# Three buffers for a transposed input, and U of graph k+2 behind both halves of the second layer's x1 W, in a two-layer graph network in split float32r

## The chip, the cores and the metric

One core of a Trainium2 chip runs the program. The metric is the device time of one execution in microseconds (us), median of several runs. TensorE is called PE here, VectorE DVE, ScalarE ACT, GpSimd POOL; SP only issues transfers.

## The reference

For each of 32 graphs with 256 nodes and 256 features, two layers, each followed by a residual and a layer norm:

```python
# layer 0 (x, A = adj)
Xw = X @ Wv + bv
e = leaky_relu(sj[:, None, :] + si[:, :, None] + ab[0], negative_slope=0.2)   # sj, si: Xw times two vectors
alpha = A * exp(e)
transition = alpha / (sum(alpha, axis=-1, keepdims=True) + 1e-12)
H = 0; Xk = X
for k in range(3):
    H = H + Xk @ Wk[k] + bk[k]
    Xk = einsum('bij,bjd->bid', transition, Xk)
x1 = layernorm(x + relu(H))
# layer 1
agg = einsum('bij,bjf->bif', adj, x1) / maximum(sum(adj), 1e-6)
out = layernorm(x1 + relu(concat([x1, agg]) @ W.T))
```

## The kernel before

All products are made in float32r with each operand split in a high and a low half, so that a product of two 256 x 256 matrices is 12 matmuls (two row blocks b, three pairs of halves, two depth blocks), through the helper at L935. The high half is a copy by ACT (`high`, L386), the low half is source minus high, by POOL (`low`, L269) or, where the source lies in PSUM, by DVE (`low`, L604).

The work on a graph c is these steps. U is x W2 with two score columns beside it (258 columns, into `u_ps`); its column sums give the scores, ACT makes exp of them into the other use of `u_ps`, and DVE multiplies with the transposed adjacency `at` to `et` (`edge_weights`, L701). VH is x times W1 and W0 (512 columns, into `vh_ps`). EU is `et` times U with row sums; DVE makes `row_inv` (L771, L773) and `v` from it (`inner_hop`, L780). EV is `et` times `v`, then the residual, statistics and normalisation give x1. x1 is transposed on PE (L943), and GO is x1 times both parts of the second layer's weights, 512 columns for each of its two row blocks, `go_product(c, 0)` and `go_product(c, 1)`; ACT copies one part to `xwx` and the high half of the other to `g_hi`, DVE makes `g_lo`. AG is the adjacency times G; DVE divides by the degree and adds (L653), makes `y2` (`second_sum`, L662, the rows call y1 and y2 both y), and POOL writes the result.

The order on each engine is written by hand. A loop of stages k = 3 to 28 works on graph k in the first layer and on k-2 and k-3 in the second; graphs 0 to 2 and the last three have their own lists before and behind it. PE's stage (L1053) is VH(k), EV(k-1), GO(k-2) block 0, a U, GO(k-2) block 1, EU(k), AG(k-2), transposition of x1(k-1). `SWITCH` is stage 5: up to it the U of a stage is that of graph k+1, from stage 6 on that of k+2, and stage 5 makes both.

x is loaded a second time in tiles (`xs`, two buffers, by SP at L179), which DVE transposes to `xt` (`transpose_x`, L735, two buffers, at the end of its stage: graph k+4, and in stage 3 both k+3 and k+4). ACT makes `xt_hi`, POOL `xt_lo` (three buffers each). `transpose_x(c)` waits for the semaphore `g_xt`, raised when POOL has made `xt_lo` of graph c-2, since this is the last reader of the buffer. POOL's stage makes `xt_lo` near its end: of k+2 in stages 3 and 4, of k+3 from stage 4 on (stage 4 makes two).

```python
                        dve.wait_ge(g_xt, done_tiled(c - 2))                  # L733, transpose_x
                if k < SWITCH:                                                # L336, POOL's stage
                    low_xt(k + 2)
                if k >= SWITCH - 1:
                    low_xt(k + 3)
```

`go_product` waits for `v_y2` of the graph before it (L1030), since `go_ps` is read by `second_sum`. `u_product` waits for `xt_lo` of its graph and for `edge_weights` (L956, L963); `ag_product` for both blocks of `g_lo` and for `at_lo` (L1036, L1037); `vh_product` for `v` of the graph before (L982); `eu_product` for `et_lo` (L996).

Of the kernel before, what the change touches and what calls it, by code (L numbers as in the profile page):

```python
# [5 lines left out]
def build(nc, x_in, adj_in, wv_in, bv_in, aw_in, ab_in, wk_in, bk_in, w1_in, out):  # L6
# [3 lines left out]
    GRAPHS, N, D = x_in.shape  # L10
    P = 128
    NB = N // P
    DB = D // P
# [5 lines left out]
    NATURAL = 2  # L19
# [4 lines left out]
    SWITCH = STEADY + 2  # L24
# [10 lines left out]
    def here(c):  # L35
        return 0 <= c < GRAPHS

    def done(c):
        return (c + 1)
# [4 lines left out]
    def landed(c, transfers=1):  # L44
        return 16 * transfers * (c // 2 + 1)
# [7 lines left out]
    def done_tiled(c):  # L53
        return (c - NATURAL + 1)

    ctx = ExitStack()
    with ctx:
        def sb(name, shape, dt=f32):
            return ctx.enter_context(nc.sbuf_tensor(name, shape, dt))

        def sem(name):
            return ctx.enter_context(nc.semaphore(name))
# [1 line left out]
        x = sb("x", [P, 2, NB, D])  # L64
        xs = sb("xs", [P, 2, DB, N // TILE, TILE])
        adjs = sb("adjs", [P, 2, NB, N // TILE, TILE])
        xt = sb("xt", [P, 2, DB, N])
        at = sb("at", [P, 4, NB, N])
        xt_hi, xt_lo = sb("xt_hi", [P, 3, DB, N], f32r), sb("xt_lo", [P, 3, DB, N], f32r)
        at_hi, at_lo = sb("at_hi", [P, 2, NB, N], f32r), sb("at_lo", [P, 2, NB, N], f32r)  # L70
# [81 lines left out]
        a_xt, a_at, a_u, a_z, a_exp, a_e = sem("a_xt"), sem("a_at"), sem("a_u"), sem("a_z"), sem("a_exp"), sem("a_e")  # L152
# [7 lines left out]
        g_xt, g_at, g_e, g_v, g_xw0 = sem("g_xt"), sem("g_at"), sem("g_e"), sem("g_v"), sem("g_xw0")  # L160
# [91 lines left out]
        def _(gp):  # L252
# [15 lines left out]
            def low(dst, src, hi, finished):  # L268
                nc.gpsimd.tensor_tensor(dst, src, hi.bitcast(f32), ALU.subtract).then_inc(finished, 1)  # L269
# [16 lines left out]
            def low_xt(c):  # L286
                if here(c):
                    gp.wait_ge(a_xt, done(c))
                    low(xt_lo[:, c % 3], xt[:, c % 2], xt_hi[:, c % 3], g_xt)

            def low_at(c):
                if here(c):
# [91 lines left out]
        def _(act):  # L384
            def high(dst, src, finished):
                nc.scalar.activation(dst, src, ACT.Copy).then_inc(finished, 1)  # L386
# [34 lines left out]
            def score_sums(c):  # L421

                if here(c):
                    act.wait_ge(p_u, done(c))
                    nc.scalar.activation(scores[:, c % 2].rearrange("p c b -> p b c"), u_ps[:, :, D:D + COLS], ACT.Identity,
                                         bias=score_half[:]).then_inc(a_scores, 1)
# [12 lines left out]
            def high_xt(c):  # L439
                if here(c):  # L440
                    act.wait_ge(v_xt, done_tiled(c))
                    if here(c - 3):
                        act.wait_ge(p_vh, done(c - 3))
                    high(xt_hi[:, c % 3], xt[:, c % 2], a_xt)

            def high_at(c):
                if here(c):
                    act.wait_ge(v_at, done(c))
                    if here(c - 2):
                        act.wait_ge(p_ag, done(c - 2))  # L450
                    high(at_hi[:, c % 2], at[:, c % 4], a_at)
# [28 lines left out]
            def high_u(c):  # L480
                if here(c):
                    act.wait_ge(p_u, done(c))
                    high(u_hi[:, c % 3, :, 0:D], u_ps[:, :, 0:D], a_u)
# [6 lines left out]
            def iteration(k):  # L490
                exponentials(k)
                high_at(k - 1)
                high_e(k)
                copy_xw(k)
                high_g(k - 2, 0)
                if k <= SWITCH:
                    score_sums(k + 1)
                    high_u(k + 1)
                else:
                    score_sums(k + 2)  # L500
                    high_u(k + 2)
                high_g(k - 2, 1)
                if k == SWITCH:
                    score_sums(k + 2)
                    high_u(k + 2)
                normalise_first(k - 1)
                if k < SWITCH:
                    high_xt(k + 2)
                if k >= SWITCH - 1:
                    high_xt(k + 3)  # L510
                high_v(k)
                high_x1(k - 1)
# [89 lines left out]
        def _(dve):  # L602
# [126 lines left out]

            def transpose_x(c):  # L730
                if here(c):
                    if here(c - 2 - NATURAL):
                        dve.wait_ge(g_xt, done_tiled(c - 2))  # L733
                    dve.wait_ge(s_xs[c % 2], landed(c - NATURAL, TRANSFERS))
                    nc.vector.transpose(xt[:, c % 2].rearrange("p d n -> p (d n)"),  # L735
                                        xs[:, c % 2].rearrange("p d q b -> p (d q b)")).then_inc(v_xt, 1)

            def transpose_adj(c):
# [24 lines left out]
            def low_u(c):  # L763
                if here(c):
                    dve.wait_ge(a_u, done(c))
                    low(u_lo[:, c % 3, :, 0:D], u_ps[:, :, 0:D], u_hi[:, c % 3, :, 0:D], v_u)
# [17 lines left out]
            def iteration(k):  # L784
                degree_inverse(k - 3)
                aggregate(k - 3)
                low_x1(k - 2)
                second_sum(k - 3)
                edge_weights(k)
                second_statistics(k - 3)  # L790
                hops(k - 1)
                first_sum(k - 1)
                first_statistics(k - 1)
                low_g(k - 2, 0)
                transpose_adj(k + 2)
                if k <= SWITCH:
                    low_u(k + 1)
                else:
                    low_u(k + 2)
                low_g(k - 2, 1)  # L800
                if k == SWITCH:
                    low_u(k + 2)
                row_inverse(k)
                inner_hop(k)
                if k == STEADY:
                    transpose_x(k + 3)
                transpose_x(k + 4)
# [120 lines left out]
        def _(pe):  # L928
# [22 lines left out]
            def u_product(c):  # L951
                if here(c):
                    if c < NATURAL:
                        pe.wait_ge(v_first, done(c))
                    else:
                        pe.wait_ge(g_xt, done_tiled(c))  # L956
                    if c < BY_DMA:
                        if here(c - 1):
                            pe.wait_ge(v_e, done(c - 1))
                    elif c == BY_DMA:  # L960
                        pe.wait_ge(v_u, done(c - 1))
                    else:
                        pe.wait_ge(v_e, done(c - 2))  # L963
                    for b in range(NB):
                        last = product(u_ps[:, b, 0:D + COLS], (xt_hi[:, c % 3], xt_lo[:, c % 3]), (w2_hi, w2_lo), b)
                    last.then_inc(p_u, 1)
# [21 lines left out]
            def eu_product(c):  # L988
                if here(c):
                    pe.wait_ge(a_xw, done(c))  # L990
                    if c < DVE_LOW:
                        pe.wait_ge(v_elo, done(c))
                    elif c >= LAST - 1:
                        pe.wait_ge(v_elo, DVE_LOW + c - (LAST - 2))
                    else:
                        pe.wait_ge(g_e, done(c - DVE_LOW))  # L996
                    for b in range(NB):
                        last = product(vh_ps[:, b, 0:D + ONES], (et_hi[:, c % 2], et_lo[:, c % 2]),
                                       (u_hi[:, c % 3], u_lo[:, c % 3]), b)
                    last.then_inc(p_eu, 1)  # L1000
# [22 lines left out]
            def go_product(c, b):  # L1023
                if here(c):
                    if c == LAST - 1:
                        pe.wait_ge(v_e, done(LAST))
                    elif c == LAST:
                        pe.wait_ge(v_v, done(LAST))
                    elif here(c - 1):
                        pe.wait_ge(v_y2, done(c - 1))  # L1030
                    pe.wait_ge(v_x1t, done(c))
                    product(go_bank(c)[:, b], (x1t_hi, x1t_lo), (wax_hi, wax_lo), b).then_inc(p_g, 1)
# [20 lines left out]
            def iteration(k):  # L1053
                vh_product(k)
                ev_product(k - 1)
                go_product(k - 2, 0)
                u_product(k + 1 if k <= SWITCH else k + 2)
                go_product(k - 2, 1)
                eu_product(k)
                if k < SWITCH:  # L1060
                    broadcast_si(k + 1)
                if k == SWITCH:
                    u_product(k + 2)
                ag_product(k - 2)
                transpose_x1(k - 1)
                if k == SWITCH:
                    broadcast_si(k + 1)
# [99 lines left out]
```

## Time and profile before

| | |
|---|---|
| time, median of 3 runs | 419.56 us (418.92 to 420.36) |
| time of the profiled execution | 420.05 us |
| its span | 418.3 us |
| PE busy | 399.2 us (95%) |
| PE weight loads busy | 354.7 us (85%) |
| DVE busy | 335.4 us (80%) |
| POOL busy | 305.5 us (73%) |
| ACT busy | 270.4 us (65%) |
| granted PE clock, mean | 0.992 |

What lies between the span and the execution's time (1.75 us) is outside the engines' work. Busy shares are those of the whole span; the stages of the loop begin at 42.29 us (stage 3), 54.31 (4), 69.56 (5), 88.8 (6), 100.63 (7) and so on, and the loop ends at 362.44. PE's matmuls overlap, so that its busy time says when it had work in flight and not at which pace.

### The profile page before, as it was taken

What the parts mean: (1) busy time and instruction counts of PE and PEld (TensorE: products, weight loads), DVE (VectorE), ACT (ScalarE), POOL (GpSimd) and SP (SyncE); (2) the same over time, 40 slices, a digit from 0 to 9 for tenths busy, and PEclk for the clock granted to TensorE, in tenths of its full rate; (3) what the DMA queues carried; (4) which work ended last, traced back from release to release, by engine and by line L of the source; (5) the groups of instructions that cost most, each with busy time, mean ns of one, the idle gap of its engine ahead of it and who ended that gap; (6) DMA issues with size and microseconds to landing.
All of it is one profiled execution on the core that took longest, in us unless ns stands there. A gap on an engine that the chain in (4) does not pass through costs nothing.

```text
span 418.3 us, 8083 instructions
## 1 busy us (share of the span) xinstructions
PE 399.2 (95%) x2479; PEld 354.7 (85%) x2479; DVE 335.4 (80%) x894; ACT 270.4 (65%) x553; POOL 305.5 (73%) x487
## 2 busy tenths in 40 slices
PE   8999979799999999999999999999999999999982
PEld 5788868689999889898998898989988999888772
DVE  4587855878888898888888988888888888787885
ACT  3667647367666767776667677766676777666541
POOL 1245867668888888888888888888888888877463
PEclk9999999899999999999999999999999999999998
DMA  7756353235455454545444545544454533211002
GB/s 182 140 94 114 82 93 81 51 70 114 86 90 113 103 111 89 114 87 115 80 104 105 107 92 111 104 99 97 85 107 106 93 86 91 62 52 38 26 27 75
DMA packets 157120, 38.44 MB, mean 92 GB/s; under 512 B 136211, under 2 KB 156820, under 8 KB 157078
## 3 DMA queue, kind: packets, MB, share of 16 engines
q1 hardware_dynamic: 156656, 37.67, 43.7%
q8 instruction: 20, 0.33, 0.4%
q14 instruction: 22, 0.18, 0.2%
q10 hardware_dynamic: 422, 0.27, 0.2%
HBM read 29.50 MB, written 8.41 MB: 91 GB/s over the span
## 4 chain that ended last, share of the span: by engine, by line
PE 80%; POOL 6%; issue 5%; POOLq 4%; ACT 3%; DVE 2%; DVEq 0%
PE vh_ps L935 27%; PE go_ps L935 27%; PE u_ps L935 11%; PE e_ps L935 9%; PE ta_ps L943 3%; POOLq L277 2%; POOL xw L310 2%; POOLq L275 1%; POOL res L326 1%; POOL v_lo L269 1%; POOL xt_lo L269 1%; PE vh_ps L977 1%; PE go_ps L949 1%; ACT x L476 1%; DVE et L701 0%
## 5 line engine op out<-in xcount | busy, mean ns | idle before, releaser
L458 ACT ACTIVATE xwx<-go_ps 128x256 f32<-128x256 f32 x60 | 23.0, 384 | 48.8 <-PE go_ps L935 48.6
L269 POOL TENSOR_TENSOR v_lo<-v,v_hi 128x512 fp32r<-128x512 f32 x30 | 38.9, 1296 | 19.6 <-ACT v_hi L386 19.6
L276 POOL TENSOR_TENSOR ln_rstd<-ln_var,minus_half 128x2 f32<-128x2 f32 x63 | 44.3, 703 | 8.9
L632 DVE BATCH_NORM_STATS2 bn<-y 128x6 f32<-128x256 f32 x126 | 47.1, 416 | 1.0
L310 POOL TENSOR_TENSOR xw<-xw,bias 128x512 f32<-128x512 f32 x32 | 41.6, 1299 | 3.6 <-ACT xw L419 3.6
L935 PE MATMUL go_ps<-wax_lo,x1t_hi 128*128 128x512 f32 x120 | 38.4, 402 | 5.8 <-DVE y L662 5.7
L935 PE MATMUL vh_ps<-w_lo,xt_hi 128*128 128x512 f32 x128 | 43.3, 420 | 0.3 <-DVE v L780 0.3
L269 POOL TENSOR_TENSOR xt_lo<-xt,xt_hi 128x512 fp32r<-128x512 f32 x30 | 39.0, 1302 | 4.8 <-ACT xt_hi L386 4.8
L269 POOL TENSOR_TENSOR et_lo<-et,et_hi 128x512 fp32r<-128x512 f32 x28 | 36.6, 1308 | 8.0 <-ACT et_hi L386 8.0
L269 POOL TENSOR_TENSOR at_lo<-at,at_hi 128x512 fp32r<-128x512 f32 x31 | 40.1, 1295 | 1.8 <-ACT at_hi L386 1.8
L935 PE MATMUL vh_ps<-w_hi,xt_hi 128*128 128x512 f32 x128 | 40.0, 393 | 0.0
L935 PE MATMUL vh_ps<-w_hi,xt_lo 128*128 128x512 f32 x128 | 40.0, 393 | 0.0
L273 POOL TENSOR_TENSOR ln_shift<-mv,minus_one 128x2 f32<-128x2 f32 x63 | 12.7, 201 | 35.9 <-DVE mv L635 35.9
L476 ACT ACTIVATE x<-y,ln_shift,ln_rstd 128x256 f32<-128x256 f32 x64 | 34.9, 598 | 6.0 <-POOL ln_shift L278 5.9
L709 DVE SCALAR_TENSOR_TENSOR e_ps<-e_ps,row_inv,xw 128x256 f32<-128x256 f32 x64 | 28.2, 487 | 12.9 <-PE e_ps L935 12.6
L935 PE MATMUL go_ps<-wax_hi,x1t_lo 128*128 128x512 f32 x120 | 38.1, 399 | 0.0
L935 PE MATMUL go_ps<-wax_hi,x1t_hi 128*128 128x512 f32 x120 | 38.0, 398 | 0.0
L326 POOL TENSOR_SCALAR res<-y,ln_rstd,ln_shift 128x256 f32<-128x256 f32 x62 | 33.8, 555 | 5.5 <-issue 5.5
L604 DVE TENSOR_TENSOR g_lo<-go_ps,g_hi 128x256 fp32r<-128x256 f32 x60 | 24.4, 408 | 13.9 <-ACT g_hi L386 13.9
L386 ACT ACTIVATE v_hi<-v 128x512 fp32r<-128x512 f32 x32 | 20.1, 630 | 21.1 <-DVE v L780 21.1
L419 ACT ACTIVATE xw<-vh_ps 128x1024 f32<-128x1024 f32 x32 | 32.3, 1010 | 0.4 <-PE vh_ps L935 0.3
L386 ACT ACTIVATE et_hi<-et 128x512 fp32r<-128x512 f32 x32 | 20.2, 632 | 18.2 <-DVE et L701 18.0
(142 smaller groups left out, 1217.5 us busy)
## 6 DMA issues: line engine op xcount, KB each, us to landing
x<-in_x SPq DMA_DIRECT2D x32, 256.0 KB, 2.7
adjs<-in_adj SPq DMA_DIRECT2D x128, 64.0 KB, 3.2
result<-res SPq DMA_DIRECT2D x31, 256.0 KB, 3.0
xs<-in_x SPq DMA_DIRECT2D x120, 64.0 KB, 2.8
si_all<-si_rows SPq DMA_DIRECT2D x25, 128.0 KB, 4.0
wk<-in_L_gnn_Wk SPq DMA_DIRECT2D x3, 256.0 KB, 6.1
wcat<-in_L_gnn_W SPq DMA_DIRECT2D x1, 512.0 KB, 4.4
si_rows<-scores SPq DMA_DIRECT2D x25, 1.0 KB, 4.1
```

The source lines that it names most:

```text
L269: nc.gpsimd.tensor_tensor(dst, src, hi.bitcast(f32), ALU.subtract).then_inc(finished, 1)
L276: nc.gpsimd.tensor_tensor(ln_rstd[:, layer], ln_var[:, layer], minus_half[:], ALU.pow)
L310: nc.gpsimd.tensor_tensor(xw[:, c % 2, :, D:2 * D], xw[:, c % 2, :, D:2 * D], bias[:, None, :].broadcast_to([P, NB, D]), ALU.add).then_inc ...
L326: last = nc.gpsimd.tensor_scalar(res[:, c % 2, b], y2[:, b], ln_rstd[:, 1, b:b + 1], ln_shift[:, 1, b:b + 1], ALU.mult, ALU.add)
L386: nc.scalar.activation(dst, src, ACT.Copy).then_inc(finished, 1)
L419: nc.scalar.activation(xw[:, c % 2], vh_ps[:], ACT.Copy).then_inc(a_xw, 1)
L458: nc.scalar.activation(xwx[:, c % 2, b], go_bank(c)[:, b, D:2 * D], ACT.Copy)
L476: last = nc.scalar.activation(x1[:, c % 4, b], y1[:, b], ACT.Identity, bias=ln_shift[:, 0, b:b + 1], scale=ln_rstd[:, 0, b:b + 1])
L604: nc.vector.tensor_tensor(dst, src, hi.bitcast(f32), ALU.subtract).then_inc(finished, 1)
L632: nc.vector.bn_stats(bn[:, b], y[:, b])
L709: nc.vector.scalar_tensor_tensor(e_ps[:, b], e_ps[:, b], row_inv[:, b:b + 1], xw[:, c % 2, b, D:2 * D], ALU.mult, ALU.add).then_inc(v_h, 1)
L935: last = nc.tensor.matmul(dst, lh[:, kb, rows], rh[:, kb], start=first, stop=True, skip_group_check=True)
```

## The change

`xt` gets a third buffer, and `transpose_x(c)` waits for `xt_lo` of c-3 in place of c-2. From stage 6 on, PE makes U of graph k+2 behind both blocks of GO(k-2), not between them; ACT takes the scores and `u_hi` behind both blocks' `xwx` and `g_hi`, and DVE makes `u_lo` behind both blocks of `g_lo`. Stages up to 5 keep their order.

```diff
-        xt = sb("xt", [P, 2, DB, N])
+        xt = sb("xt", [P, 3, DB, N])
...
-                    low(xt_lo[:, c % 3], xt[:, c % 2], xt_hi[:, c % 3], g_xt)
+                    low(xt_lo[:, c % 3], xt[:, c % 3], xt_hi[:, c % 3], g_xt)
...
                 if k <= SWITCH:
                     score_sums(k + 1)
                     high_u(k + 1)
-                else:
-                    score_sums(k + 2)
-                    high_u(k + 2)
                 high_g(k - 2, 1)
-                if k == SWITCH:
+                if k >= SWITCH:
                     score_sums(k + 2)
                     high_u(k + 2)
...
-                    if here(c - 2 - NATURAL):
-                        dve.wait_ge(g_xt, done_tiled(c - 2))
+                    if here(c - 3 - NATURAL):
+                        dve.wait_ge(g_xt, done_tiled(c - 3))
...
                 if k <= SWITCH:
                     low_u(k + 1)
-                else:
-                    low_u(k + 2)
                 low_g(k - 2, 1)
-                if k == SWITCH:
+                if k >= SWITCH:
                     low_u(k + 2)
...
                 go_product(k - 2, 0)
-                u_product(k + 1 if k <= SWITCH else k + 2)
+                if k <= SWITCH:
+                    u_product(k + 1)
                 go_product(k - 2, 1)
+                if k > SWITCH:
+                    u_product(k + 2)
                 eu_product(k)
```

DVE's list in a stage from 6 on, from the statistics of the first layer to `v`. Before:

```order
L635 BN_AGGR mv1<-bn1 128x2 x2
L604 TENSOR_TENSOR g_lo<-go_ps,g_hi 128x256
L743 STREAM_TRANSPOSE at<-adjs 128x512
L604 TENSOR_TENSOR u_lo<-u_ps,u_hi 128x2x256
L604 TENSOR_TENSOR g_lo<-go_ps,g_hi 128x256
L771 TENSOR_SCALAR row_inv<-vh_ps 128x2
L773 RECIPROCAL row_inv<-row_inv 128x2
L780 SCALAR_TENSOR_TENSOR v<-vh_ps,row_inv,xw 128x256 x2
```

and in the changed kernel, whose line numbers from L496 on are lower by up to 5:

```order
L632 BN_AGGR mv1<-bn1 128x2 x2
L601 TENSOR_TENSOR g_lo<-go_ps,g_hi 128x256
L740 STREAM_TRANSPOSE at<-adjs 128x512
L601 TENSOR_TENSOR g_lo<-go_ps,g_hi 128x256
L601 TENSOR_TENSOR u_lo<-u_ps,u_hi 128x2x256
L768 TENSOR_SCALAR row_inv<-vh_ps 128x2
L770 RECIPROCAL row_inv<-row_inv 128x2
L777 SCALAR_TENSOR_TENSOR v<-vh_ps,row_inv,xw 128x256 x2
```

The second block's `g_lo` has moved ahead of `u_lo`, and `u_lo` now stands right in front of `row_inv`.

PE's list in the same stages, from GO block 0 to the start of EU (w2, xt: U; wax, x1t: GO). Before:

```order
L935 MATMUL go_ps<-wax_lo,x1t_hi 128x512 [waits v_x1t,v_y2]
...
L935 MATMUL go_ps<-wax_hi,x1t_lo 128x512 x2
L935 MATMUL go_ps<-wax_hi,x1t_hi 128x512 x2
L935 MATMUL u_ps<-w2_lo,xt_hi 128x258 [waits v_e,g_xt]
...
L935 MATMUL u_ps<-w2_hi,xt_lo 128x258 x2
L935 MATMUL u_ps<-w2_hi,xt_hi 128x258 x2
...
L935 MATMUL go_ps<-wax_lo,x1t_hi 128x512 [waits v_x1t,v_y2]
...
L935 MATMUL vh_ps<-u_lo,et_hi 128x258 [waits g_e,a_xw]
```

and in the changed kernel:

```order
L930 MATMUL go_ps<-wax_lo,x1t_hi 128x512 [waits v_x1t,v_y2]
...
L930 MATMUL go_ps<-wax_hi,x1t_lo 128x512 x2
L930 MATMUL go_ps<-wax_hi,x1t_hi 128x512 x2
L930 MATMUL go_ps<-wax_lo,x1t_hi 128x512 [waits v_x1t,v_y2]
...
L930 MATMUL u_ps<-w2_lo,xt_hi 128x258 [waits v_e,g_xt]
...
L930 MATMUL u_ps<-w2_hi,xt_lo 128x258 x2
L930 MATMUL u_ps<-w2_hi,xt_hi 128x258 x2
...
L930 MATMUL vh_ps<-u_lo,et_hi 128x258 [waits g_e,a_xw]
```

The twelve matmuls of U stand behind the six of GO block 1; the number of instructions and what each waits for are the same on every engine, but for the buffer wait of `transpose_x`.

## Rows read from the trace of the kernel before

**Rows 1.** Waits of PE over the span: total us, times, longest.
```profile
PE go_ps L935 <- DVE y L662: 5.7, 2, 3.0
```
**Rows 2.** Windows: stages 3 and 4, a part of 5, stages 7 to 28.
```profile
core 0: us, PE busy (x) PEld busy (x) DVE busy (x) ACT busy (x) POOL busy (x), PEclk, DMA share, GB/s
42.29:54.31 12.02, 12.02 (x82) 10.95 (x80) 10.10 (x28) 8.22 (x18) 9.84 (x15) 1.00 0.40 82
54.31:69.56 15.25, 12.56 (x82) 11.03 (x80) 9.97 (x28) 8.30 (x19) 9.38 (x15) 1.00 0.40 81
...
77.00:80.80 3.80, 3.78 (x13) 3.23 (x14) 3.55 (x10) 2.20 (x4) 1.28 (x1) 0.55 0.26 41
...
100.63:362.44 261.81, 261.81 (x1676) 237.40 (x1674) 222.23 (x595) 183.33 (x375) 216.61 (x330) 1.00 0.48 98
```
**Rows 3.** Timeline, stage 4: start us, us, engine, instruction [idle before <-releaser].
```profile
54.49 5.83 SPq L179 DMA_DIRECT2D xs<-in_x  x6
...
58.33 0.71 DVE L735 STREAM_TRANSPOSE xt<-xs 128x512 f32<-128x512 f32 x1 [3.96 <-POOL xt_lo L269]
...
61.45 0.73 PE L935 MATMUL go_ps<-wax_lo,x1t_hi 128*128 128x512 f32 x2 [2.69 <-DVE y L662]
```
**Rows 4.** Timeline, stage 5.
```profile
72.57 2.52 POOL L269 TENSOR_TENSOR xt_lo<-xt,xt_hi 128x512 fp32r<-128x512 f32 x2
...
73.61 0.40 PE L935 MATMUL e_ps<-v_hi,et_hi 128*128 128x256 f32 x2
...
73.91 0.71 DVE L735 STREAM_TRANSPOSE xt<-xs 128x512 f32<-128x512 f32 x1 [5.20 <-POOL xt_lo L269]
...
77.02 1.01 PE L935 MATMUL go_ps<-wax_lo,x1t_hi 128*128 128x512 f32 x2 [3.01 <-DVE y L662]
...
81.49 0.62 PE L935 MATMUL go_ps<-wax_lo,x1t_hi 128*128 128x512 f32 x2
```
**Rows 5.** Timeline, a stage of the steady loop (it begins at 195.82).
```profile
200.11 0.64 PE L935 MATMUL go_ps<-wax_lo,x1t_hi 128*128 128x512 f32 x2
...
201.13 1.33 POOL L269 TENSOR_TENSOR et_lo<-et,et_hi 128x512 fp32r<-128x512 f32 x1
...
202.96 0.63 PE L935 MATMUL go_ps<-wax_lo,x1t_hi 128*128 128x512 f32 x2
...
204.36 0.40 PE L935 MATMUL vh_ps<-u_lo,et_hi 128*128 128x258 f32 x2
...
205.25 0.42 DVE L604 TENSOR_TENSOR g_lo<-go_ps,g_hi 128x256 fp32r<-128x256 f32 x1 [0.54 <-ACT g_hi L386]
...
205.56 0.40 PE L935 MATMUL vh_ps<-u_hi,et_hi 128*128 128x258 f32 x2
205.79 0.30 PEld L935 LDWEIGHTS go_ps<-g_lo,at_hi 128*128 128x128 f32 x2
205.83 0.48 PE L935 MATMUL go_ps<-g_lo,at_hi 128*128 128x258 f32 x2
206.00 0.16 DVE L771 TENSOR_SCALAR row_inv<-vh_ps 128x2 f32<-128x2 f32 x1 [0.32 <-PE vh_ps L935]
...
206.14 0.40 PE L935 MATMUL go_ps<-g_hi,at_lo 128*128 128x258 f32 x2
...
206.40 0.88 DVE L780 SCALAR_TENSOR_TENSOR v<-vh_ps,row_inv,xw 128x256 f32<-128x256 f32 x2
...
207.72 0.71 PE L935 MATMUL vh_ps<-w_lo,xt_hi 128*128 128x512 f32 x2
```
**Rows 6.** Groups by form, PE, 100.63 to 362.44: count, busy us, mean ns.
```profile
L935 PE MATMUL go_ps<-g_lo,at_hi 128*128 128x258 f32 x88 | 19.5, 302 | 0.0
...
L935 PE MATMUL go_ps<-g_hi,at_lo 128*128 128x258 f32 x88 | 17.8, 284 | 0.0
```
**Rows 7.** Timeline, stage 5, where AG and `u_lo` follow U directly.
```profile
85.80 0.40 PE L935 MATMUL go_ps<-g_lo,at_hi 128*128 128x258 f32 x2
...
86.78 0.69 DVE L604 TENSOR_TENSOR u_lo<-u_ps,u_hi 128x512 fp32r<-128x512 f32 x1 [2.58 <-ACT u_hi L386]
87.39 0.15 DVE L771 TENSOR_SCALAR row_inv<-vh_ps 128x2 f32<-128x2 f32 x1
```

More of the change, by code:

```diff
@@ L443, in high_xt @@
                         act.wait_ge(p_vh, done(c - 3))
-                    high(xt_hi[:, c % 3], xt[:, c % 2], a_xt)
+                    high(xt_hi[:, c % 3], xt[:, c % 3], a_xt)
             def high_at(c):
@@ L731, in transpose_x @@
                 if here(c):
-                    if here(c - 2 - NATURAL):
-                        dve.wait_ge(g_xt, done_tiled(c - 2))
+                    if here(c - 3 - NATURAL):
+                        dve.wait_ge(g_xt, done_tiled(c - 3))
                     dve.wait_ge(s_xs[c % 2], landed(c - NATURAL, TRANSFERS))
-                    nc.vector.transpose(xt[:, c % 2].rearrange("p d n -> p (d n)"),
+                    nc.vector.transpose(xt[:, c % 3].rearrange("p d n -> p (d n)"),
                                         xs[:, c % 2].rearrange("p d q b -> p (d q b)")).then_inc(v_xt, 1)
```

## The prediction
> **What bounds the kernel now.** I read the waits of PE first, since PE is the busiest engine: its one large wait is for DVE's `y2`, twice, 5.7 us together [rows 1]. The windows then say where that is. Stage 3 takes 12.02 us and PE is busy in all of them; stage 4 has the same PE list and takes 15.25 us, with PE busy in 12.56; in a part of stage 5 PE is busy but the granted clock is 0.55, half speed; and from stage 7 to 28 PE is busy in all of 261.81 us, which is 22 stages of 11.90 us [rows 2]. So the steady loop is bound by PE, and the time that can be had in whole microseconds lies in stages 4 and 5.
>
> The timeline of those stages shows what PE waits for. DVE stood idle for 3.96 us in front of a transposition of x, until POOL had made an `xt_lo`; everything that DVE had queued behind it came late, `y2` of the second layer among it, and PE stood 2.69 us in front of GO [rows 3]. This is `transpose_x(7)`, the second of the two at the end of stage 3, which needs the buffer of graph 5; POOL makes `xt_lo` of graph 5 only near the end of its own stage 3. In stage 5 it is `transpose_x(8)` and `xt_lo` of graph 6: DVE idle for 5.20 us, PE for 3.01 us [rows 4]. From stage 5 on POOL is a graph further ahead, and no later transposition waits. When PE comes back in stage 5 it is slow: GO block 0 and U take 77.02 to 81.49, 4.47 us [rows 4], while the same 18 matmuls take 200.11 to 202.96, 2.85 us, in the steady loop [rows 5]. The granted clock is 0.55 there [rows 2], the lower of the levels 1.2 and 2.4 GHz for nearly all of the window, and PE had been idle before it fell. After the 2.69 us of stage 4 it stayed at 1.00 [rows 2].
>
> In the steady loop there is one small loss that busy time hides. DVE's `g_lo` of block 1 ends at 205.67, and the weights of AG that are made of it load at 205.79, 0.23 us after the last pair of EU's matmuls began, hence with no lead on the matmul at 205.83 [rows 5]. Where the operand was long there, in stage 5 behind U, AG's first pair begins at 85.80 with a duration of 0.40 [rows 7], in the loop it has 0.48 and the pair behind it comes 0.31 us later [rows 5], where EU's pairs come 0.24 us apart (1.20 us from 204.36 to 205.56 for five of them). Over 22 stages the matmuls on `g_lo` average 302 ns against 284 for the next form [rows 6].
>
> **The change part by part.**
> *Third buffer, stage 4.* `transpose_x(7)` now needs `xt_lo` of graph 4, made before the loop. DVE was free 3.96 us ahead of 58.33, at 54.37. PE was released 3.12 us after the transposition began (58.33 to 61.45), so it would be released at about 57.5; it needs GO at 58.76 (61.45 less 2.69). That leaves 1.3 us of slack, and the wait goes whole. What is late next is nothing: `et` too comes inside its place of a normal stage. Stage 4 then takes what stage 3 takes with the same list: 15.25 - 12.02 = **3.23 us**, which includes 0.5 us of small delays that followed from the late DVE.
>
> *Third buffer, stage 5.* `transpose_x(8)` needs `xt_lo` of graph 5, which POOL makes in stage 3 and ends about when the first stall ended (58.33). The 5.20 us of DVE go, more than the 3.01 us that PE lost. EV's last pair begins at 73.61, so GO could begin 0.24 us later, at 73.85, and its block 1 by the steady pace 2.85 us after that, at 76.70, in place of 81.49: **4.79 us**, of which about 3.1 are the wait and 1.6 the low clock and the slow restart. The rest of stage 5 (two U's, the wait of the x1 transposition) stays.
>
> *The load of the tiles.* The wait could pass to `xs`. The load for graph 8 is issued from 54.49, six issues taking 5.83 us, of which it has the first four [rows 3]; the transposition would start at about 66, near the end of a stage 4 of 12.02 us. Some 8 us are left for the data to land. It costs nothing.
>
> *The move of U, 23 stages (6 to 28).* PE's work is the same; GO block 1 begins and ends 1.45 us earlier (12 matmuls at 0.12 us), so `g_hi` and `g_lo` of block 1 come more than 1 us earlier and AG's weights load ahead. It gives back 0.03 us at the first matmul (205.83 against 205.56 + 0.24) and 0.07 at the next pair (0.31 against 0.24), or by the means four matmuls at 18 ns, 0.07, plus the 0.03. 23 x 0.10 = **2.3 us**. Bounds: nothing, if the late weight load is not the wait, and 0.15 a stage, 3.5 us, if the pair behind profits too; I take 0.10, since rows 5 and rows 6 agree on it. The Trainium skill (Perfetto Trace Analysis, Identifying the Most-Contended Engine) says that PE's matmul busy share is no good measure of how close it is to its limit. Read by busy time alone, 261.81 of 261.81, this term would be 0 and the sum 8.0; by the starts it is 2.3, and the trace agrees with the page.
>
> *What comes later through it.* U ends 1.4 us later. ACT's scores and `u_hi` and DVE's `u_lo` follow; `u_lo` now stands in front of `row_inv`, which PE's next VH waits for through `v`. Rows 7 have just this order: `row_inv` 1.59 us after U's last place on PE is over (85.80 to 87.39). Behind EU, `row_inv` starts 1.64 us after EU begins (204.36 to 206.00). U now ends where EU begins, so `u_lo` is over about 0.05 us before `row_inv` may start; it costs nothing, but barely. If it slips, there is a second cover: `v` ends at 207.28 and VH begins at 207.72 [rows 5], 0.44 us, and 0.34 once AG is 0.10 shorter. ACT's normalisation of x1 starts a few tenths later, and PE reads it only behind AG. On SP, `store_si(k+2)` comes 1.4 us later, and behind it the adjacency tiles of k+4, a store, the spread of the scores and the tiles of k+6; all are read a stage (11.9 us) or two later. `exp` of the next graph waits for `u_lo`, but runs only behind the start of the next VH (207.72), with `u_lo` over before `row_inv` (206.00) [rows 5]. All of it is priced at nothing.
>
> *Third buffer in the steady loop.* No transposition waits there, so nothing.
>
> **Sum.** 3.23 + 4.79 + 2.3 = 10.3 us against the profiled execution, 420.05 us (span 418.3), gives 409.7. The profiled execution lies 0.5 us above the median of 419.56, so the median of the changed kernel is forecast at **409.3 us**.
>
> **Rivals.**
> (a) *AG gains nothing*: the late load is fixed cost, or something else ends there just after `g_lo`. Gain 8.0, time 411.5. Against it: rows 7, where the same product starts without the delay. Chance 0.18.
> (b) *The clock was not low in the runs that were timed.* What rows 2 and 4 show is one execution: a wait of 2.69 us with the clock kept, and one of 3.01 us with the clock lost, so near each other that another execution may keep both or lose both. If the timed ones kept it, the low clock's 1.6 us is not there to be won: 419.56 - 8.7 = 410.9. The Trainium skill (TensorE: Matmul & The Clock Gate, Part 1: The HAM clock gate) says that the gate works on a window that runs freely of the kernel's start, so that the moment of a change differs from run to run; by that rule, 410.9 for some runs. Nothing in one trace speaks against it. Chance 0.08.
> (c) *POOL takes DVE's place in stage 5.* POOL makes two `xt_lo` in stage 4, 2.52 us where it usually spends 1.3 [rows 4], so `et_lo` of the next stage comes 1.26 us later. In the steady loop it ends at 202.46 and EU begins at 204.36 [rows 5], 1.9 us: 0.6 are left, so I expect no wait. If POOL is another subtraction (1.3 us) behind, PE loses 0.7, and two 2.0: 410 to 411.3. Chance 0.08.
> (d) *Slower: `u_lo` holds up `v`.* The one place is DVE's queue, `u_lo` in front of `row_inv` in 23 stages. If `u_lo` is x later than rows 7 say, each stage costs x - 0.39 us (0.05 and 0.34 of cover). It eats the 8.0 us of stages 4 and 5 from x = 0.74, and the kernel is slower by 0.3% (1.26 us) from x = 0.80, some 421. For it: the cover is thin, and ACT now has four copies of GO and the scores in front of `u_hi`. Against it: GO ends 1.45 us before U does, and in rows 7 `u_hi` followed U without delay. Chance 0.03.
> (e) *The change doesn't do what it says*: another wait holds the same transpositions, on tiles or on `xt_hi`'s reader, and PE waits as before: 417 to 419.6. Chance 0.03.
>
> **How the numbers follow.** The forecast with all three terms has 0.60, and its own range is 408.4 to 410.3. The range over the cases reaches down to 407.9 (the upper bound of the third term) and up to 412.0, past (a), (b) and (c), with half a microsecond for the spread of the medians; (d), (e) and the tails, about 0.1, are left out. A measurement here can tell about 0.3%, 1.26 us, from no change. (a), (b), (c) and the forecast are all faster by much more: 0.94; (e) is shared, with 0.03 for no change; (d) is 0.03 for slower.
>
> **What would show it.** In the changed profile the waits of PE should have no row for `y2` in the loop; stage 4 should take 12.0 us and stage 5 14.4; no window there should have a clock under 1.00; DVE should not wait for `xt_lo`. The steady stages should take 11.80 us, the matmuls on `g_lo` average 284 ns, and their weights load 0.1 us ahead of them. DVE's idle time in front of `g_lo` (0.54 a stage) should reappear in front of `u_lo`, waiting for `u_hi`, and that in front of `row_inv` should vanish. If stages 4 and 5 keep a wait, the first two terms are wrong; if the steady stage stays at 11.90, the third; if it grows, (d) is at work.

## The result, and the profile after

The changed kernel takes 409.99 us (median of 4 runs, 409.01 to 410.64), the kernel before 419.9 us in the same comparison; the ratio is 0.9765, 95% interval 0.9738 to 0.9792. The forecast was 409.3 us, in 407.9 to 412.0. The profiled execution took 410.01 us, its span is 408.2 us, 10.1 less than before.

The windows of the changed kernel, cut at the starts of VH: stages 3, 4, 5 and 6, stages 7 to 28, and what lies behind the loop.

```profile
core 0: us, PE busy (x) PEld busy (x) DVE busy (x) ACT busy (x) POOL busy (x), PEclk, DMA share, GB/s
42.70:54.71 12.01, 12.01 (x81) 10.94 (x79) 10.11 (x29) 8.23 (x18) 9.86 (x15) 1.00 0.38 81
54.71:66.74 12.03, 12.03 (x81) 10.96 (x80) 10.70 (x30) 8.76 (x19) 9.86 (x15) 1.00 0.54 109
66.74:81.10 14.36, 13.90 (x93) 12.42 (x91) 10.20 (x29) 8.47 (x20) 11.05 (x16) 1.00 0.30 64
81.10:92.92 11.82, 11.82 (x77) 10.73 (x77) 10.35 (x28) 8.39 (x18) 9.87 (x15) 1.00 0.53 105
92.92:352.25 259.33, 259.33 (x1676) 235.68 (x1674) 221.58 (x595) 182.07 (x375) 216.74 (x330) 1.00 0.50 99
352.25:408.20 55.95, 45.66 (x271) 38.44 (x269) 42.88 (x120) 27.49 (x58) 33.29 (x60) 0.95 0.19 48
```

Stages 5 and 6 of the kernel before, cut in the same way (VH of stage 6 begins there at 88.70):

```profile
69.56:88.70 19.14, 15.67 (x93) 13.71 (x91) 10.85 (x29) 8.66 (x20) 11.51 (x17) 0.91 0.24 52
88.70:100.63 11.93, 11.93 (x77) 10.80 (x77) 10.50 (x28) 8.50 (x18) 9.84 (x15) 1.00 0.53 109
```

Against these and [rows 2]: stage 4 has gone from 15.25 to 12.03 us (3.22 less, forecast 3.23), stage 5 from 19.14 to 14.36 (4.78 less, forecast 4.79) and stage 6 from 11.93 to 11.82 (0.11 less, forecast 0.10). No stage of the loop has a clock under 1.00. Stages 7 to 28 have gone from 261.81 to 259.33, 2.48 less, 11.90 to 11.79 a stage, with the same busy share: all of it. Behind the loop 55.86 us (362.44 to 418.3) became 55.95, and stage 4 begins 0.40 later. The sum, -3.22 - 4.78 - 0.11 - 2.48 + 0.09 + 0.40, is the 10.1 us between the spans.

PE's longest waits now are these; the row of [rows 1] is gone.

```profile
PE ta_ps L938 <- ACT x L476: 2.9, 5, 0.8
PE go_ps L944 <- POOL ident L259: 1.6, 1, 1.6
```

The timeline of stages 4 and 5, with the rows that answer to [rows 3, 4]:

```profile
54.07 1.29 DVE L732 STREAM_TRANSPOSE xt<-xs 128x512 f32<-128x512 f32 x2
...
57.03 0.68 DVE L659 SCALAR_TENSOR_TENSOR y<-go_ps,x 128x512 f32<-128x512 f32 x1
57.41 1.30 POOL L269 TENSOR_TENSOR xt_lo<-xt,xt_hi 128x512 fp32r<-128x512 f32 x1
...
59.01 0.64 PE L930 MATMUL go_ps<-wax_lo,x1t_hi 128*128 128x512 f32 x2
...
66.08 0.70 DVE L732 STREAM_TRANSPOSE xt<-xs 128x512 f32<-128x512 f32 x1
...
69.43 2.56 POOL L269 TENSOR_TENSOR xt_lo<-xt,xt_hi 128x512 fp32r<-128x512 f32 x2
...
71.03 0.64 PE L930 MATMUL go_ps<-wax_lo,x1t_hi 128*128 128x512 f32 x2
```

The two transpositions of stage 3 run back to back (x2 at 54.07), ahead of the `xt_lo` at 57.41 that the second used to wait for, and the one of stage 4 at 66.08 runs 3.3 us ahead of the pair of `xt_lo` at 69.43. `y2` ends at 57.71 and GO begins at 59.01, 1.3 us of slack, as worked out.

A steady stage (it begins at 199.01), for [rows 5]:

```profile
207.25 0.39 DVE L601 TENSOR_TENSOR g_lo<-go_ps,g_hi 128x256 fp32r<-128x256 f32 x1
...
207.56 0.40 PE L930 MATMUL vh_ps<-u_lo,et_hi 128*128 128x258 f32 x2
...
208.54 0.69 DVE L601 TENSOR_TENSOR u_lo<-u_ps,u_hi 128x512 fp32r<-128x512 f32 x1 [0.90 <-ACT u_hi L386]
...
208.88 0.31 PEld L930 LDWEIGHTS go_ps<-g_lo,at_hi 128*128 128x128 f32 x2
209.00 0.40 PE L930 MATMUL go_ps<-g_lo,at_hi 128*128 128x258 f32 x2
...
209.20 0.16 DVE L768 TENSOR_SCALAR row_inv<-vh_ps 128x2 f32<-128x2 f32 x1
209.24 0.40 PE L930 MATMUL go_ps<-g_hi,at_lo 128*128 128x258 f32 x2
...
209.60 0.88 DVE L777 SCALAR_TENSOR_TENSOR v<-vh_ps,row_inv,xw 128x256 f32<-128x256 f32 x2
...
210.81 0.71 PE L930 MATMUL vh_ps<-w_lo,xt_hi 128*128 128x512 f32 x2
```

`g_lo` of block 1 ends at 207.64, and AG's weights load at 208.88, 0.12 us ahead of their matmul, where they had 0.04. AG's pairs follow at 0.24 us from the first. DVE's idle time stands in front of `u_lo`. `row_inv` begins 1.64 us after EU, unchanged, and `v` ends at 210.48, 0.33 us before VH. The groups by form, 92.92 to 352.25, for [rows 6]: the difference between the two forms is gone.

```profile
L930 PE MATMUL go_ps<-g_hi,at_lo 128*128 128x258 f32 x88 | 17.7, 283 | 0.0
L930 PE MATMUL go_ps<-g_lo,at_hi 128*128 128x258 f32 x88 | 17.7, 283 | 0.0
```

### The profile page after: what moved, and what is told of

Read it like the earlier page. It is cut to its first block, busy times and chain, and to the rows that moved or that the text cites. A ratio compares the mean times of both kernels' runs of the same rounds, so it can differ in the third digit from the quotient of the medians.

```text
span 408.2 us, 8082 instructions
## 1 busy us (share of the span) xinstructions
PE 394.6 (97%) x2479; PEld 351.9 (86%) x2479; DVE 334.7 (82%) x894; ACT 269.3 (66%) x553; POOL 305.9 (75%) x487
## 4 chain that ended last, share of the span: by engine, by line
PE 85%; issue 4%; POOL 3%; POOLq 3%; ACT 3%; DVE 1%; DVEq 0%
PE vh_ps L930 30%; PE go_ps L930 29%; PE u_ps L930 11%; PE e_ps L930 10%; PE ta_ps L938 4%; POOLq L277 1%; POOLq L275 1%; POOL xw L310 1%; POOL res L326 1%; PE vh_ps L972 1%; PE go_ps L944 1%; ACT x L476 1%; ACT xw L419 0%; ACT z L409 0%; DVE et L698 0%
## 5 line engine op out<-in xcount | busy, mean ns | idle before, releaser
L601 DVE TENSOR_TENSOR u_lo<-u_ps,u_hi 128x512 fp32r<-128x512 f32 x32 | 22.0, 687 | 25.1 <-ACT u_hi L386 25.1
L706 DVE SCALAR_TENSOR_TENSOR e_ps<-e_ps,row_inv,xw 128x256 f32<-128x256 f32 x64 | 28.3, 488 | 10.6 <-PE e_ps L930 10.4
L930 PEld LDWEIGHTS vh_ps<-w_hi,xt_lo 128*128 128x128 f32 x128 | 24.3, 190 | 5.8
```

Source lines behind the costliest of these rows:

```text
L601: nc.vector.tensor_tensor(dst, src, hi.bitcast(f32), ALU.subtract).then_inc(finished, 1)
L706: nc.vector.scalar_tensor_tensor(e_ps[:, b], e_ps[:, b], row_inv[:, b:b + 1], xw[:, c % 2, b, D:2 * D], ALU.mult, ALU.add).then_inc(v_h, 1)
L930: last = nc.tensor.matmul(dst, lh[:, kb, rows], rh[:, kb], start=first, stop=True, skip_group_check=True)
```

## The experiments

The kernel before, run beside them, had medians of 419.56 us (e1 to e4), 419.71 (e5 to e8) and 419.64 (e9 to e12).

### The two parts apart

e1 has the buffer alone:

```diff
-        xt = sb("xt", [P, 2, DB, N])
+        xt = sb("xt", [P, 3, DB, N])
...
+                    if here(c - 3 - NATURAL):
+                        dve.wait_ge(g_xt, done_tiled(c - 3))
```

The new buffer's index, `c % 3`, goes with it in three more lines.

> The kernel before with the third xt buffer and its wait on c-3 alone; U stays between the GO blocks. My theory (both stalls of DVE go, the gains of the two parts add): 8.0 us faster than before, about 411.9 us; stage 4 12.0 us, stage 5 14.4, steady stages still 11.90, PE's wait for y2 gone. Rival (the move of U makes the larger part, or the parts help each other): less than 7 us faster.

Measured: 411.56 us, ratio 0.9812 (0.9792 to 0.9832), 8.0 less. In its trace stages 4 and 5 take as long as in the changed kernel, stages 7 to 28 keep 11.90 us, and the wait for `y2` is gone.

e2 has the new order alone, with the buffer's lines as before.

> The changed order of PE, ACT and DVE from stage 6 on, with two xt buffers and the old wait. My theory: 2.3 to 2.6 us faster than before, about 417.4 us; stages 4 and 5 keep 15.25 and 19.2 us, steady stages 11.79. Rival (AG's late start is a fixed cost and the 11.79 came from the buffer): no change, 419.9 us, steady 11.90.

Measured: 416.41 us, ratio 0.9933 (0.991 to 0.9955), 3.1 less. Its stages 7 to 28 take 259.33 us, just as in the changed kernel, and PE's first wait is that of the kernel before:

```profile
PE go_ps L930 <- DVE y L659: 5.7, 2, 3.0
```

So the two parts are independent, and by the stages they add: the buffer takes 8.0 us out of stages 4 and 5, the order 2.6 us out of stages 6 to 28. The medians, 8.0 and 3.1 less, sum to 11.1 where both together gave 9.9 (and 10.4 in e9, below); the intervals of e1 and e2 reach some 0.9 us to either side, which leaves room for that.

### Which stall makes what, and the clock

e3 and e4 give one of the two waits back in the changed kernel (7 in e3, 8 in e4):

```diff
-                        dve.wait_ge(g_xt, done_tiled(c - 3))
+                        dve.wait_ge(g_xt, done_tiled(c - 2 if c == 7 else c - 3))
```

> The changed kernel, but transpose_x(7) alone waits for xt_lo of graph 5 as before; transpose_x(8) keeps the new wait. My theory: the stall of stage 4 comes back alone, 3.2 us slower than the changed kernel, about 413.2 us, granted clock 1.00 in stage 4 and 5. Rival (the two stalls are one, the second follows from the first): both come back, or none.

> The changed kernel, but transpose_x(8) alone waits for xt_lo of graph 6 as before. My theory: PE waits about 2.9 us in stage 5 and, if the clock then falls as before, GO block 0 and U run at half pace: 4.6 us slower than the changed kernel, about 414.6. Rival (the low clock needed the stall of stage 4 as well, or hangs on chance): 2.9 us slower, about 412.9, with clock 1.00; if it hangs on chance, some runs at one and some at the other.

Measured: e3 413.46 us (412.95 to 415.56), e4 413.39 us (413.01 to 414.23), where 413.2 and 414.6 were expected. In the profiled executions each stall came back alone. The windows of e3, stage 4, and then of e4, stage 5 up to its wait's end and behind it:

```profile
54.48:69.71 15.23, 12.56 (x81) 11.04 (x80) 10.73 (x30) 8.31 (x19) 9.37 (x15) 1.00 0.41 82
```
```profile
65.64:72.70 7.06, 4.45 (x27) 3.73 (x25) 2.98 (x8) 2.58 (x6) 6.25 (x5) 0.97 0.25 60
72.70:76.50 3.80, 3.73 (x14) 3.16 (x15) 3.55 (x11) 2.20 (x4) 1.28 (x1) 0.61 0.28 44
```

The wait of PE in each, e3 first:

```profile
61.60 0.73 PE L930 MATMUL go_ps<-wax_lo,x1t_hi 128*128 128x512 f32 x2 [2.67 <-DVE y L659]
```
```profile
72.77 1.22 PE L930 MATMUL go_ps<-wax_lo,x1t_hi 128*128 128x512 f32 x2 [2.67 <-DVE y L659]
```

e3's stage 4 takes 3.2 us more than that of the changed kernel. e4's stages 5 and 6 take 4.3 us more (4.6 expected): 2.67 of wait, and 1.6 with the clock down, at 0.61 behind the wait and already 0.97 up to 72.70, so that it fell while PE was still waiting.

The two waits are equally long, and only one of them lost the clock, so the length of the wait does not decide. In the profiles the clock goes with the stage: in stage 4 it was kept in all three profiled executions that have the wait (the kernel before and e2 with 2.69 us, e3 with 2.67), in stage 5 it was lost in all three (the kernel before 3.01 us, e2 3.02, e4 2.67). What sets the two stages apart is open. The Trainium skill (TensorE: Matmul & The Clock Gate, Part 1: The HAM clock gate) says that the moment at which the clock changes differs from run to run, as the gate's window isn't tied to the kernel's start. The profiled executions neither show that nor rule it out, since the wait of a stage ended alike each time.

For the executions without a profile only the mean clock is on record, and it holds something else as well. Behind PE's last matmul, where PE has nothing left to do, the granted clock falls in every profile; how long it is low there differs from one execution to the next. The last 7.2 us of the changed kernel, and of e9, which is the same kernel again:

```profile
401.00:408.20 7.20, 0.00 (x0) 0.00 (x0) 3.48 (x12) 0.00 (x0) 3.19 (x8) 0.61 0.21 73
```
```profile
400.40:407.60 7.20, 0.00 (x0) 0.00 (x0) 3.40 (x12) 0.00 (x0) 3.09 (x8) 0.77 0.21 73
```

The clock was at 1.00 in all the rest of both, so that this alone gives the one a mean clock of 0.993 and the other 0.996. e3's profiled execution has 0.993 and took 412.95 us; its three others have 0.990, 0.990 and 0.986 and took 413.25, 413.68 and 415.56. The end of the kernel hardly accounts for so much low clock, so some of them may have lost it in stage 4 too, but where it was low is not recorded.

### What AG's start waited for

e5 leaves ACT and DVE in the old order and moves U on PE only:

```diff
                     high_u(k + 1)
+                else:
+                    score_sums(k + 2)
+                    high_u(k + 2)
                 high_g(k - 2, 1)
-                if k >= SWITCH:
+                if k == SWITCH:
...
                     low_u(k + 1)
+                else:
+                    low_u(k + 2)
                 low_g(k - 2, 1)
-                if k >= SWITCH:
+                if k == SWITCH:
```

> The changed kernel with the new order on PE alone: ACT and DVE from stage 6 on take scores, u_hi and u_lo between the two blocks of g_hi and g_lo, as before. My theory (AG starts when g_lo of block 1 is there): g_lo of block 1 then comes after u_lo, about 2.0 us after EU begins in place of 0.1 us, AG waits some 0.8 us a stage, 23 stages, about 19 us slower than the changed kernel, 429 us, steady stages 12.6. Rival (the gain came from two GO blocks side by side on PE): stays near 410.

Measured: 426.58 us, ratio 1.0169 (1.0132 to 1.0206), with stages of 12.58 us (12.6 expected; the 429 us expected for the whole were 2.4 too many). Rows of a steady stage:

```profile
202.59 0.69 DVE L604 TENSOR_TENSOR u_lo<-u_ps,u_hi 128x512 fp32r<-128x512 f32 x1 [1.21 <-ACT u_hi L386]
203.19 0.41 DVE L604 TENSOR_TENSOR g_lo<-go_ps,g_hi 128x256 fp32r<-128x256 f32 x1
203.72 0.30 PEld L935 LDWEIGHTS go_ps<-g_lo,at_hi 128*128 128x128 f32 x2 [0.73 <-issue]
203.75 0.48 PE L935 MATMUL go_ps<-g_lo,at_hi 128*128 128x258 f32 x2 [0.55 <-DVE g_lo L604]
```

The weights load 0.12 us after `g_lo` ends at 203.60, the same lag as in [rows 5] (205.67 and 205.79), so there too AG waited for this operand. Two GO blocks side by side on PE, which the rival held for the gain, are here as well, and the kernel is slower than before: the halves must move with the products.

e6 keeps the new order everywhere and holds up `g_lo` of block 1 with two spare transpositions:

```diff
+                if k > SWITCH:
+                    for i in range(2):
+                        nc.vector.transpose(dose[:, i], wk[:, 0].rearrange("p d n -> p (d n)"))
                 low_g(k - 2, 1)
```

> The changed kernel with two spare transpositions on DVE (0.62 us each by their starts) in front of g_lo of block 1, from stage 6 on; their output isn't used. My theory: g_lo of block 1 ends about 1.24 us later, 0.12 us before AG's weights should load, so AG's start is late again as in the kernel before: stage 11.88 to 11.92, 2.3 to 3 us slower than the changed kernel, the matmuls on g_lo at 300 ns. Rival (the order of products on PE made the gain): 11.79 a stage and 284 ns.

Measured: 411.09 us, 11.85 us a stage, 0.065 more than in the changed kernel where 0.09 to 0.13 was expected, and for the matmuls on `g_lo`, in the groups by form from 92.47 to 353.23:

```profile
L934 PE MATMUL go_ps<-g_lo,at_hi 128*128 128x258 f32 x88 | 18.9, 297 | 0.0
```

The timeline of one of its stages:

```profile
207.68 0.40 PE L934 MATMUL vh_ps<-u_lo,et_hi 128*128 128x258 f32 x2
...
208.56 0.39 DVE L602 TENSOR_TENSOR g_lo<-go_ps,g_hi 128x256 fp32r<-128x256 f32 x1
...
209.07 0.30 PEld L934 LDWEIGHTS go_ps<-g_lo,at_hi 128*128 128x128 f32 x2
209.12 0.46 PE L934 MATMUL go_ps<-g_lo,at_hi 128*128 128x258 f32 x2
```

`g_lo` ends at 208.95 and the load comes 0.12 us later, as in the other cases; AG starts 1.44 us after EU, which is on time, and only the pair behind it is late. So `g_lo` was a few hundredths less late than in the kernel before, and the cost about half. The direction is that of the theory; the size was missed. Another way to have `g_lo` sooner, `g_hi` ahead of `xwx` on ACT without any other move, wasn't tried, so what it would give is open.

### How thin the cover on DVE is

e7 and e8 put a spare transposition between `u_lo` and `row_inv`:

```diff
                     low_u(k + 2)
+                if k > SWITCH:
+                    nc.vector.transpose(dose[:, 0:256], ...)      # e8: 512
```

> The changed kernel with one spare transposition of 128x256 on DVE between u_lo and row_inv, from stage 6 on, about 0.35 us; its output isn't used. My theory (first cover 0.05, second 0.33 us before VH begins): 0 to 0.1 us a stage, 0 to 2 us slower than 410. Rival (no second cover, each delay of row_inv counts whole): 0.35 x 23, 8 us slower.

> The same with 128x512, 0.62 us. My theory: 0.62 less 0.33 to 0.25 of cover, 0.29 to 0.37 us a stage, 7 to 9 us slower than 410. Rival (each delay counts whole): 14 us; rival (DVE has idle time enough to hide it): nothing.

Measured: e7 410.27 us with stages of 11.82; e8 415.79 us with stages of 12.08. Rows of e8:

```profile
210.25 0.69 DVE L602 TENSOR_TENSOR u_lo<-u_ps,u_hi 128x512 fp32r<-128x512 f32 x1 [0.58 <-ACT u_hi L387]
...
210.86 0.70 DVE L800 STREAM_TRANSPOSE dose<-wk 128x512 f32<-128x512 f32 x1
...
211.49 0.12 DVE L769 TENSOR_SCALAR row_inv<-vh_ps 128x2 f32<-128x2 f32 x1
...
211.84 0.88 DVE L778 SCALAR_TENSOR_TENSOR v<-vh_ps,row_inv,xw 128x256 f32<-128x256 f32 x2
...
212.77 0.30 PEld L933 LDWEIGHTS vh_ps<-w_lo,xt_hi 128*128 128x128 f32 x2 [0.25 <-DVE v L778]
```

The 0.63 us from 210.86 to 211.49 cost 0.29 a stage, and 0.36 us, measured in the same way in e7, cost 0.03: the time between `v` and VH, 0.33 us in the changed kernel, hid the rest. Rival (d) of the prediction is a real mechanism, with 0.33 us of cover and not the 0.39 that it was given, and the change stays inside it. e8's time is 5.8 us over the 409.99, under the 7 to 9 expected for the whole; its stage is where it was expected.

### The changed kernel again, and two more moves

> The changed kernel once more, as the measure for the next run on the same chip. 409.9 us; the parts of the gain again 3.2 us in stage 4, 4.8 in stage 5, 2.5 in the steady loop.

Measured: 409.24 us, ratio 0.975 (0.9725 to 0.9775), with the same stages: 12.03 us in stage 4 and 11.79 in the loop.

e10 adds two moves to it, one in stage 5 and one in the first list behind the loop, where DVE's and ACT's halves move with PE's:

```diff
+                if k == SWITCH:
+                    normalise_first(k - 1)
                 if k >= SWITCH:
                     score_sums(k + 2)
                     high_u(k + 2)
-                normalise_first(k - 1)
+                if k != SWITCH:
+                    normalise_first(k - 1)
...
             ev_product(LAST - 3)
+            go_product(LAST - 4, 1)
             u_product(LAST)
-            go_product(LAST - 4, 1)
```

> The changed kernel with two more moves: in stage 5 ACT normalises x1 in front of the scores and u_hi of graph 7, and in the first list behind the loop U stands behind both GO blocks too, with its copies. My theory: in stage 5 ACT is idle for 2.25 us ahead of those scores and the wait of the x1 transposition (0.5 us) goes, 14.4 us; in the list behind the loop AG is 0.5 us shorter, but the transposition of x1 waits for ACT there (0.4 us now), which waits for POOL, so that most of it is lost. Together 0.5 to 1.0 us faster than the changed kernel. Rival (later waits take it back): no difference.

Measured: 409.11 us (408.68 to 409.87), 0.1 less than e9, which can't be told from none. The rival holds, and its rows say where each gain went:

```profile
80.17 0.73 PE L933 MATMUL vh_ps<-w_lo,xt_hi 128*128 128x512 f32 x2 [0.65 <-DVE v L780]
...
363.54 0.63 PE L941 MATMUL ta_ps<-ident,x 128*128 128x128 f32 x4 [0.63 <-ACT x L476]
```

In stage 5 the x1 transposition came in time, but VH of graph 6 then waited for `v`, 0.65 us, since `u_lo` of graph 7 stands in front of `row_inv` there and its U ends late; stage 5 took 14.36 us, exactly as without the move. Behind the loop AG was over sooner, and the x1 transposition waited 0.63 us for ACT (0.42 in the changed kernel), which waited for POOL.

### POOL behind in stage 5

```diff
+                if k == SWITCH - 1:
+                    for i in range(1):      # e12: 2
+                        nc.gpsimd.tensor_tensor(dose[:, i], wk[:, 0], wk[:, 1], ALU.subtract)
```

> The changed kernel with one spare POOL subtraction (1.3 us, output not used) at the end of its stage 4, the backlog of rival (c). By the trace, et_lo of stage 5 ends 0.8 us before EU: PE waits about 0.5 us once, 410.5 us. Rival (POOL's order gives more room than that): nothing.

> The same with two (2.6 us): PE waits about 1.8 us in stage 5 in front of EU, 411.7 us, with the clock at 1.00 as the wait is short. Rival (it costs more, since the low clock comes with it): over 413.

Measured: 409.96 and 411.19 us, 0.7 and 1.95 over e9. PE waited in front of EU of stage 5; the row of e11, and that of e12:

```profile
75.79 0.48 PE L934 MATMUL vh_ps<-u_lo,et_hi 128*128 128x258 f32 x2 [0.42 <-POOL et_lo L270]
```
```profile
76.58 0.48 PE L934 MATMUL vh_ps<-u_lo,et_hi 128*128 128x258 f32 x2 [1.66 <-POOL et_lo L270]
```

`et_lo` came 1.25 us later in e11 and 2.5 us later in e12, and stage 5 grew from 14.36 us to 15.01 and 16.25. So POOL has 0.6 us to spare there, as the prediction gave it, and past that it costs one for one. The granted clock of stage 5 stayed at 1.00 in both; the window of e12:

```profile
66.22:82.47 16.25, 14.13 (x93) 12.34 (x91) 10.18 (x29) 8.46 (x20) 13.51 (x18) 1.00 0.26 56
```

## Why the prediction came out as it did

**The terms.** *Third buffer, stage 4*: 3.23 forecast, 3.22 measured, and e3 gives it back alone. *Third buffer, stage 5*: 4.79 forecast, 4.78 measured; e4 gives back 4.3, with a wait 0.3 us shorter than that of the kernel before. *The move of U*: 2.3 forecast over 23 stages, 2.6 measured, 0.113 a stage against 0.10; e2 has it alone. For the first two the mechanism is as it was written, and the agreement to a hundredth is in part luck. The third is 0.3 us too small. The three terms sum to 10.6 us against the 10.3 forecast, and the spans differ by only 10.1, since stage 4 begins 0.40 us later in the changed kernel's profile and what is behind the loop takes 0.09 more. The late start is no part of the change: e9, the same kernel, begins stage 3 at 41.99 us, the profiled execution of the changed kernel at 42.70 and the kernel before at 42.29. By the medians the gain is 9.9 us; that the time is 409.99 and not 409.3 comes in part from the kernel before, which took 419.9 us in this comparison and 419.56 in the one that the forecast started from.

**What was costed at nothing.** The tile loads: no transposition of x waited for them. SP's queue: nothing waited on SP that hadn't before. `u_lo` in front of `row_inv`: 1.59 and 1.64 us were read, and DVE had no wait for PE left in front of `row_inv`, while EU's distance to it stayed at 1.64. The idle time in front of `u_lo` is 0.90 us and not the 0.54 that was named for it, since the 0.32 in front of `row_inv` went there too.

**The rivals.** (a) is out: the matmuls on `g_lo` fell from 302 to 283 ns, and e5 and e6 move the cost with the operand. (c) has its mechanism confirmed by e11 and e12, but POOL's spare 0.6 us were not used up in the changed kernel. (d) likewise by e8. (e) is out by e1. (b) is the one that is not fully settled. It took the two waits, 2.69 and 3.01 us, as too near each other for the one to keep the clock and the other to lose it for good. e3 and e4 bear out that the length does not decide, yet the outcome hung on the stage in all profiled executions and did not swing as the rival needs. Whether the low clock was in the timed executions of the kernel before is argued from the means. 17 of the 19 that ran beside the experiments have a mean clock of 0.991 or 0.992. At 0.992 the clock was at the lower level for some 6.7 us of 418 (0.008 x 418, doubled, as the lower level is half), and the end of the kernel makes up no more than 5.8 of that in any profile (e3; 5.6 by the changed kernel's window above). So most of them very likely had the low stretch; the two at 0.993 could be either.

## What to carry to other kernels

Two single stalls of 3 us in a loop that is otherwise full came from the stages where a schedule changes its lead: there the order of producer and last reader of a buffer differs from the steady loop's. Here a third buffer, which only those two stages needed, brought 8.0 us, and the move in 23 stages 2.6. An engine that is busy in all of a window can still lose a tenth of a microsecond a stage to weights that load too late; compare the mean duration of equal matmuls on different operands. And when a product moves on PE, its copies on the other engines must move with it, or the reader waits for more than was won: in e5 0.79 us a stage were lost, where the whole move wins 0.11. A mean clock over a whole execution is a weak witness for a stretch inside it, since the idle end of the kernel moves it as much.

## What the runs showed of the hardware

- A wait of PE of 2.67 us in stage 5 (e4) came with the lower clock level for some microseconds, and stage 5 lost 1.6 us on top of the wait; one of 2.67 us in stage 4 (e3) left the clock at 1.00.
- Six matmuls of 512 columns and twelve of 258 took 4.47 us behind a stall with the clock down and 2.85 us in the steady loop.
- A weight load that comes 0.04 us ahead of its matmul in place of 0.12 costs PE, with no wait shown in the profile, 0.03 us at the first matmul and 0.07 at the pair behind it (the steady loop before).
- Behind the last matmul, with PE idle, the mean granted clock of the last 7.2 us was 0.61 in one execution of the changed kernel and 0.77 in another (e9).
- The profiled executions begin stage 3 between 41.37 us (e5) and 42.70 us (the changed kernel) after the span's start. The two of the changed kernel differ by 0.7 us there and take 309.55 and 309.54 us for the loop: between these two the start of the kernel, and not the loop, makes the difference.
